# Statistics in the last block, five q, k, v steps in the sample's end, and other orders of work within a block

**Trace summary.** The page is one execution under the profiler, slowest core; times in us unless marked ns, Lnnn a source line. Parts: engine busy times, 40 slices in busy tenths (PEclk is TensorE's granted clock), DMA queues, the critical chain, the costliest instruction groups (busy, mean ns, idle before and its releaser), DMA issues.

```text
span 5325.6 us, 76502 instructions
## 1 busy us (share of the span) xinstructions
PE 4729.2 (89%) x20322; PEld 2297.3 (43%) x20322; DVE 3338.4 (63%) x5932; ACT 2960.7 (56%) x5262; POOL 1813.1 (34%) x2328
## 2 busy tenths in 40 slices
PE   5999789998799979999879987999987998799997
PEld 3333444444433344444443334444444333444443
DVE  4554678784455367878445536787844553788884
ACT  2444577774344457777434445777733443676773
POOL 2000355564200035556420013555532001355553
PEclk9999789999799978999979997999997999799998
DMA  2000000000000000000000000000000000000000
GB/s 89 0 0 0 3 17 14 28 14 27 37 0 0 0 3 17 14 28 15 27 37 0 0 0 3 17 14 28 15 30 33 0 0 0 5 15 18 23 21 32
DMA packets 35588, 82.80 MB, mean 16 GB/s; under 512 B 4641, under 2 KB 4865, under 8 KB 34305
## 3 DMA queue, kind: packets, MB, share of 16 engines
q1 hardware_dynamic: 35328, 79.91, 4.4%
HBM read 46.34 MB, written 25.17 MB: 13 GB/s over the span
## 4 chain that ended last, share of the span: by engine, by line
PE 68%; issue 12%; DVE 10%; ACT 6%; POOL 2%; DMA 1%; DVEq 0%; ACTq 0%; SPq 0%; POOLq 0%
PE ps L460 16%; PE ps L623 10%; PE ps L610 9%; PE ps L433 5%; PE ps L545 5%; PE ps L444 4%; PE ps L407 3%; PE ps L699 2%; PE ps L704 2%; DVE ps L1566 2%; PE ps L673 1%; POOL arena L1301 1%; PE ps L683 1%; DVE arena L1661 1%; PE ps L717 1%
## 5 line engine op out<-in xcount | busy, mean ns | idle before, releaser
L460 PE MATMUL ps<-arena 128*97 128x512 f32 x2048 | 1058.3, 600 | 45.1 <-ACT arena L1142 45.1
L1142 ACT ACTIVATE arena<-ps 128x512 f32<-128x512 f32 x1024 | 603.5, 596 | 833.7 <-PE ps L444 831.4
L1566 DVE SCALAR_TENSOR_TENSOR ps<-arena,vec,ps 128x512 f32<-128x512 f32 x1344 | 915.1, 746 | 60.0 <-ACT ps L1048 55.7
L1497 DVE TENSOR_REDUCE maxes<-ps 128x1 f32<-128x512 f32 x896 | 591.8, 686 | 441.5 <-PE ps L407 437.7
L1415 POOL TENSOR_TENSOR x_sample<-x_sample,arena 128x512 f32 x96 | 121.6, 1267 | 1658.3 <-ACT arena L1133 1658.3
L545 PE MATMUL ps<-x_sample,w_in 128*128 (+2 forms) x1344 | 631.6, 608 | 7.4 <-ACT arena L1034 7.4
L623 PE MATMUL ps<-arena,w_out 128*128 128x512 f32 x1152 | 521.7, 604 | 20.9 <-DVE arena L1906 20.9
L610 PE MATMUL ps<-x_sample,w_in 128*128 (+1 forms) x1152 | 526.6, 597 | 0.0
L1301 POOL TENSOR_TENSOR arena<-arena 128x384 f32<-128x384 f32 x256 | 281.8, 1101 | 700.7 <-ACT arena L866 700.7
L460 PEld LDWEIGHTS ps<-arena 128*97 128x97 f32 x2048 | 326.6, 165 | 368.2 <-ACT arena L1142 166.7
L1238 POOL TENSOR_TENSOR arena<-arena 128x512 f32<-128x512 f32 x256 | 331.8, 1296 | 424.1 <-ACT arena L1061 421.7
(11 more groups left out here) (203 smaller groups left out, 7522.9 us busy)
## 6 DMA issues: line engine op xcount, KB each, us to landing
out<-x_sample SPq DMA_DIRECT2D x96, 256.0 KB, 2.0
x_sample<-x SPq DMA_DIRECT2D x96, 256.0 KB, 3.1
w_in<-win SPq DMA_DIRECT2D x4, 2496.0 KB, 11.0
arena<-arena SPq DMA_DIRECT2D x64, 128.0 KB, 2.4
x_sample<-x SPq DMA_DIRECT2D x3, 2048.0 KB, 12.1
arena<-wproj SPq DMA_DIRECT2D x4, 576.0 KB, 4.6
w_out<-wout SPq DMA_DIRECT2D x1, 1152.0 KB, 18.7
kf<-consts SPq DMA_DIRECT2D x1, 619.0 KB, 17.1
```

Source lines behind the costliest of these rows:

```text
L460: mm = nc.tensor.matmul(ps[0:97, bass.ds(out_bank(qb), 1), :].rearrange("p a n -> p (a n)"), v_t[:, st - 1, :], p_sb[:, (st - 1) % 4, :], ...
L1142: nc.scalar.activation(p_sb[:, st % 4, :], ps[:, st % 2, :], ACT.Exp, scale=QK ** -0.5).then_inc(s["exps"], 1)
L1497: V.tensor_reduce(maxes[:, n // NB, n % NB:n % NB + 1], ps[:, 2 + n % 2, :], AX.X, ALU.max)\
L1566: ins = V.scalar_tensor_tensor(shaped(acc[:, t, :], ROWS, W) if last else bank, pre[:, t, dy:dy + ROWS, dx:dx + W], vec[:, V_CW + 9 * t + ...
```

**Starting point.**

| what | before |
|---|---|
| median of 3 runs | 5334.0 us (5326.71 to 5335.72) |
| the profiled execution: its time, its span | 5327.38 us, 5325.6 us |
| TensorE (PE) matmul busy | 4729.2 us, 89% |
| VectorE (DVE) busy | 3338.4 us, 63% |
| ScalarE (ACT) busy | 2960.7 us, 56% |
| GpSimd (POOL) busy | 1813.1 us, 34% |
| chain that ended last: PE, issue, DVE, ACT, POOL | 68%, 12%, 10%, 6%, 2% |
| mean granted TensorE clock | 0.937 |

**Reference program.**

```python
x = x + attention(gn(x))        # gn: statistics of 32 groups of channels
x = x + state_space(gn(x))

def attention(x):               # per sample
    xa, skip = x[:96], x[96:]
    xn = layernorm over the 96 channels of xa
    q, k, v = bn(w_qkv @ xn)    # 16, 16 and 96 rows
    out = softmax(q.T @ k / 4) applied to v
    return bn(w_proj @ relu(concat(out, skip)))

def state_space(u):
    z, xBC, dt = split(in_proj @ u)          # 768, 896 and 12 rows
    xBC = silu(conv3x3(xBC)); dt = softplus(dt + bias)
    y = chunked_scan(xBC, dt) + D * x        # 12 heads, state 64
    y = layernorm(y) * norm_w + norm_b
    return out_proj @ (y * z)
```

**Change tried.** At the sample's end: the next sample's last two column blocks are also loaded into a staging array, whose place is that of `pre`, `acc` once the convolutions are over. VectorE takes all statistics of the next sample in units 6 and 7 of block 7, and the group sums, roots and scales follow in its last unit. A third meeting point frees the arena, and q, k, v steps 0 to 4 of the next sample stand between the end stage's instructions; steps 5 to 10 follow in the loop of samples. The first sample's steps 0 to 4 stand ahead of the loop, and the last sample prepares a fifth one (zeros) that is not used. The first maxima of the scores, before taken from step 3 on, are taken in steps 5 to 10. The arrays of the arena are laid out anew, and the centring's bank is 7 instead of 0.

In the blocks: the step-size product is not accumulated over three input tiles, but its three parts go to rows 0, 32 and 64 of one bank, and a product with a matrix of ones sums them where a transpose stood. The order strings of all four engines differ. TensorE's loop over blocks 1 to 5 is unrolled.

```diff
-        MEETS = 2
+        MEETS = 3
+        K1 = 5
+        MAX_IN = {5: (0, 1), 6: (2,), 7: (3, 4), 8: (5,), 9: (6,), 10: (7,)}
...
+                    for m in range(CT):
+                        sp.dma_start(x_stage[:, i - (NB - 2), m, :],
+                                     src[(b + 1) * CT + m, :, bass.ds(i * TB, TB)]).then_inc(s["x_staged"], 16)
...
+        def prep_pe(pe, b, k):
+
+            if k < NB:
+                xvar_pe(pe, b, k)
+                qkv_pe(pe, b, k)
+            if k + 1 < NB:
+                if k >= K1:
+                    half = (k + 1) % 2
+                    pe.wait_ge(s[f"x_block{half}"], ONE + 16 * CT * (NB // 2) * b)
+                centre_pe(pe, b, k + 1)
...
-        PE_AT = ("s e0 a0 x e1 m1 e2 a1 d Z0",
-                 "e0 y x e1 w a6 Z1 e2",
-                 "s e0 y e1 a2 x Z2 e2 Z3 a3 w",
+        PE_AT = ("s e0 a0 e1 m1 x e2 a1 d Z0",
+                 "e0 x y e1 w a6 e2 Z1",
+                 "s e0 y e1 a2 Z2 x e2 Z3 a3 w",
...
-                mm = nc.tensor.matmul(ps[0:NH, it.bank("d"), :], w_dt[:, k, :], xs_[:, k, bass.ds((it.i + 1) * TB, TB)],
-                                      start=(k == 0), stop=(k == CT - 1))
+                mm = nc.tensor.matmul(ps[PART * k:PART * (k + 1), it.bank("d"), :], w_dt[:, k, :],
+                                      xs_[:, k, bass.ds((it.i + 1) * TB, TB)], start=True, stop=True)
...
-                with pe.Fori(1, NB - 2) as i:
+                b1 = pe.snap(b + 1)
+                for i in range(1, NB):
                     block_pe(pe, b, i)
-                block_pe(pe, b, NB - 2)
-                block_pe(pe, b, NB - 1)
                 G = b * NB + NB
                 it = Items(b, NB)
+                cen_bias_pe(pe, b1)
                 mean_pe(pe, it, G - 1)
-                pe.wait_ge(s["y_read"], ONE + NU * G)
-                variance_pe(pe, G - 1).then_inc(s["extra_mm"], 1)
-                for name in END[1:]:
-                    item_pe(pe, it, G, name)
-                meet(pe, b, 1)
+                all_there(pe, MEETS * b + 2)
+                first_centre_pe(pe, b1)
+                prep_pe(pe, b1, 0)
+                prep_pe(pe, b1, 1)
+                pj_wait(pe, it, "R")
+                variance_pe(pe, G - 1, it.bank("R"), 0).then_inc(s["extra_mm"], 1)
+                prep_pe(pe, b1, 2)
+                spread_root_pe(pe, it, G - 1)
+                prep_pe(pe, b1, 3)
+                out_pe(pe, it, 0)
+                out_pe(pe, it, 1)
+                prep_pe(pe, b1, 4)
+                out_pe(pe, it, 2)
+                arrive(pe)
...
-        DVE_AT = ("m x t",
-                  "c4 y w x t c6",
-                  "c5 x y c2 t w",
-                  "c5 x t y w",
-                  "c6 r f y x n0 t n1 w n2 n3 n4",
+        DVE_AT = ("m x t",
+                  "c4 x y w t c6",
+                  "c5 x y c2 w t",
+                  "x c5 t y w",
+                  "c6 r y f x n0 w n1 t n2 c3 n3 n4",
...
+                        if i == NB - 1 and u == NU - 2:
+                            for n in range(CT):
+                                x_stats_dve(dve, b, i - 2, n)
+                            for n in range(2 * CT):
+                                staged_stats_dve(dve, b, NB - 2 + n // CT, n % CT)
...
```

More of the change, by code:

```diff
@@ L66 @@
 K_M96 = K_EPS + 1
-NK = K_M96 + 1
+K_SUM = K_M96 + 1
+NK = K_SUM + NH
 B_ID, B_BIG, B_SEL = 0, 128, 256
@@ L81, in constants @@
     k[:, K_EPS] = 1e-5
+    for h in range(NH):
+        k[h:CT * PART:PART, K_SUM + h] = 1
     per = C // GROUPS
@@ L188, in program @@
         q_st, k_st = take(L, BF16), take(L, BF16)
-        v_t = shaped(take(32 * 97), 32, 97)
-        w_proj = shaped(take(CT * C), CT, C)
+        rec = take(TB)
+        at[0] = XT_ * (ROWS + 2) * WP
+        negmax = shaped(take(4 * KS), 4, KS)
+        rec_b = take(TB)
         wall_raw = take(P)[0:PD]
         bn_rows = shaped(take(4 * P), 4, P)
+        at[0] = XT_ * (ROWS + 2) * WP + XT_ * TB
+        v_t = shaped(take(32 * 97), 32, 97)
+        at[0] = XT_ * (ROWS + 2) * WP + 2 * XT_ * TB
+        p_sb = shaped(take(4 * TB), 4, TB)
+        cat = shaped(take(CT * TB), CT, TB)
+        proj_y = shaped(take(CT * TB), CT, TB)
+        nm_f, nm_h, nm_m = take(TB), take(TB, BF16), take(TB, BF16)
         xc = shaped(take(2 * TB), 2, TB)
@@ L291, in _ @@
                 sp.dma_start(w_in[:], win[:]).then_inc(s["win_loaded"], 16)
-                for n in range(MEETS - 1):
-                    meet(sp, b, n)
+                all_there(sp, MEETS * b)
+                meet(sp, b, 0)
                 def repeat_c(G):
@@ L327, in _, with gn_sums_pe @@
                     reload(sp.snap(G - 1), i - 1, (i - 1) % 2)
+                sp.wait_ge(s["conv_done"], ONE + VT * NB * b + VT * NB)
+                own(sp)
+                sp.wait_ge(s["tap_added"], ONE + len(TAPS) * NB * b + len(TAPS) * NB)
+                own(sp)
                 for i in (NB - 2, NB - 1):
-                    store(sp.snap(b * NB + i), i)
-                    reload(sp.snap(b * NB + i), i, i % 2)
-                meet(sp, b, MEETS - 1)
+                    for m in range(CT):
+                        sp.dma_start(x_stage[:, i - (NB - 2), m, :],
+                                     src[(b + 1) * CT + m, :, bass.ds(i * TB, TB)]).then_inc(s["x_staged"], 16)
+                arrive(sp)
+                store(sp.snap(b * NB + NB - 2), NB - 2)
+                reload(sp.snap(b * NB + NB - 2), NB - 2, 0)
+                all_there(sp, MEETS * b + 2)
+                store(sp.snap(b * NB + NB - 1), NB - 1)
+                reload(sp.snap(b * NB + NB - 1), NB - 1, 1)
+                arrive(sp)
             sp.wait_ge(s["stored"], ONE + 16 * B * CT * NB)
-        def gn_pe(pe, n):
+            for half in range(2):
+                sp.wait_ge(s[f"x_block{half}"], ONE + 16 * CT * (NB // 2) * B)
+        def gn_sums_pe(pe, n):
             pe.wait_ge(s["stats_ready"], ONE + n + 1)
@@ L392, in first_max_pe @@
                                  k_st[0:QR, u * TB:(u + 1) * TB], start=True, stop=True).then_inc(s["max_scores"], 1)
+        def prep_pe(pe, b, k):
[7 more added lines that the diff above has]
+                centre_pe(pe, b, k + 1)
+            firsts = MAX_IN.get(k, ())
+            for u in firsts[:1]:
+                first_max_pe(pe, b, u, 0)
+            if 0 <= k - 2 < NB:
+                turn_qk_pe(pe, b, k - 2)
+            for u in firsts[:1]:
+                first_max_pe(pe, b, u, 1)
+            for u in firsts[1:]:
+                first_max_pe(pe, b, u, 0)
+                first_max_pe(pe, b, u, 1)
         KT = L // P
@@ L725, in block_pe @@
             for u, names in enumerate(PE_AT):
+                if i == NB - 1 and u == NU:
+                    gn_sums_pe(pe, 2 * b + 2)
                 for name in names.split():
@@ L752, in _ @@
                              stop=True).then_inc(s["w_beta"], 1)
-            with pe.Fori(0, B) as b:
[L754 to L772, removed]
+            gn_pe(pe, 0)
+            cen_bias_pe(pe, 0)
+            first_centre_pe(pe, 0)
+            for k in range(K1):
+                prep_pe(pe, 0, k)
+            with pe.Fori(0, B) as b:
+                pe.wait_ge(s["out_read"], ONE + CT * NB * b)
+                for k in range(K1, NB + 3):
+                    prep_pe(pe, b, k)
+                all_there(pe, MEETS * b)
                 turn_pe(pe, b * NB, b * NB)
@@ L794, in beta_pe @@
                             if m == XT_ + NT:
-                                rows, w = NH, w_dt[:, k, :]
+                                rows, w = NH, w_dt[:, k, 0:NH]
                             else:
@@ L1095, in stack_act, with prep_act @@
             nc.scalar.copy(k_st[0:QR, u * TB:(u + 1) * TB], ps[0:QR, 5, :]).then_inc(s["qk_stacked"], 1)
+        def prep_act(act, b, k):
+            if k < NB:
+                std_act(act, b, k)
+            if 0 <= k - 1 < NB:
+                high_act(act, b, k - 1)
+            if k + 1 < NB:
+                xc_act(act, b, k + 1)
+            if 0 <= k - 2 < NB:
+                stack_act(act, b, k - 2)
         @block.scalar
@@ L1106, in _ @@
             act.wait_ge(s["vec_prepared"], ONE + 1)
-            with act.Fori(0, B) as b:
[L1108 to L1119, removed]
+            gn_act(act, 0)
+            act.wait_ge(s["cen_b_ready"], ONE + 1)
+            xc_act(act, 0, 0)
+            for k in range(K1):
+                prep_act(act, 0, k)
+            with act.Fori(0, B) as b:
+                for k in range(K1, NB + 3):
+                    prep_act(act, b, k)
+                all_there(act, MEETS * b)
                 def take_max(g):
@@ L1220, in _ @@
                 it = Items(b, NB)
-                for t in range(NT):
+                b1 = act.snap(b + 1)
+                gn_act(act, 2 * b + 2)
+                arrive(act)
+                all_there(act, MEETS * b + 2)
+                act.wait_ge(s["cen_b_ready"], ONE + b1 + 1)
```

(93 more changed lines are left out.)

143 lines of the change are left out of this document (79 added, 64 removed), and 16 rows, old and new, of tables (ACT_AT, PE_AT).

**After the run.** New time over old: 1.0024, so close to no change.

The kernel became slightly slower: 5342.44 us median of 9 runs (5337.77 to 5349.19) against 5330.15 us for the kernel before (5320.51 to 5335.72), a ratio of 1.0024 with a 95% interval of 1.0014 to 1.0033. The profiled execution has a span of 5338.6 us; before it was 5325.6 us.

The account below looks back on a forecast made before the run. The prediction held that a serial chain, not an engine, bounds the kernel where samples hand over. Handover -74 us, step-size product -25 and new orders -20 gave 5215 us, between 5140 and 5285 (faster by over 0.2%: 0.90).

Parts of the forecast that it names:

- the handover: Between samples: 31 us won at each of three handovers, less costs at the last and first sample; sum -74 us.
- the three-part step-size product: In each of 32 blocks: three parts may overlap, saving at most some 1.7 us a block; counted as 25 us.
- the new orders: Changed order of work in the engines: may bring 20 us, with either sign possible.
- The prediction's way to the other side: Tail steps each delay root and residuals 7 us, extra waits and orders (2 us a block) cost: about 5365 us; slower 0.06.
- the place lies where VectorE and waits share the chain: Step-size product in the blocks: its saving falls where VectorE and waits share the chain, so 25 us were counted.
- From the start of the last residual to step 5: At a handover: 55.6 us lie between the last residual and q, k, v step 5, before added costs are taken off.
- The end stage: Block 7's last product to last residual, 38 us: grows by 16 us with statistics and steps 0 to 4, so 40 won.
- Steps 5 to 10: The q, k, v steps left after the handover: carry eight maxima instead of six, about 6 us more.
- Block 7: Last block of a sample: has nine statistics more to take, about 3 us.
- The first sample: Start of the kernel: gains nothing from the handover and gets later maxima, 3 us lost.
- the last: Last sample: prepares a sample that does not exist and pays about 16 us.

**Why the prediction was wrong.**

The forecast was 5215 us, 5140 to 5285, a gain of some 2%; the kernel became 0.24% slower. All three terms of the sum failed. Put in one after the other, in this order, the handover changed the time by -29 us (forecast -74), the three-part step-size product by +8 (forecast -25, and the +8 are not clear of the noise), the new orders by +34 (forecast -20): together +13 instead of -119.

**The orders of work, forecast as -20 us, either sign: this is the main cause of the loss.** With the four order strings put back and all else of the change kept, the kernel takes 5303.9 us against 5325.9 us for the kernel before on the same chip, a gain of 0.39%; with the new orders it is a loss of 0.24%. The new orders so cost 0.63%, about 34 us. One line of VectorE's order makes three quarters of it: putting this line back alone brought 25 us, and changing it alone in the kernel before cost 32 us. In unit 4 it puts VectorE's product of decay and scores behind a scaling and the state's sum (and the step size's finish behind the taking of y, which was not tested apart). TensorE waits for that product (25.9 us in 24 waits over the whole span, 5.6 us before), and its granted clock stands at half for longer: for 246 us of blocks 0 to 6, before 150. The wait alone costs little: a block with the wait and the full clock has a period of 89.5 us, with the line put back, and so without the wait, 89.2; blocks in which the clock fell behind the wait took 90.0 and 91.3. With the line put back 205 us at half clock are left. Why the clock falls in one block and not in the next, with the same wait, is open. The prediction had the orders as a gain of 20 us with an open sign and gave no row for it. The step that failed is this term, put down without reading which instruction of VectorE releases TensorE in each unit and how long before it is needed. In unit 4 of one middle block, that product starts 1.95 us ahead of TensorE's first half of y in the kernel before, and 0.29 us behind its start in the changed one. The prediction's way to the other side had the new orders cost 2 us a block; blocks 0 to 6 lost 1.1 us each.

**The step-size product in three parts, forecast as -25 us.** The mechanism was right: its busy time on TensorE fell from 93.3 to 37.4 us, the three parts do overlap, while the products that turn and sum it rose from 13.3 to 33.6 us, which the prediction left out. What it is worth depends on the rest of the block. With the new orders, taking it out again cost 43 us. With the old orders, the kernel without it was no slower (0.9946 without, 0.9961 with it): of a middle block, the 1.6 us won in unit 0 and 1.1 us in unit 6 are lost in units 1, 2, 4 and 5. The prediction's remark that the place lies where VectorE and waits share the chain was the right doubt; the 25 us beside it took a half of the saving without showing which wait ends next. Part of the difference lies in the clock: with the new orders the blocks stood at half clock for 277 us without the three parts and 246 with them, with the old orders for 143 and 205. Why is not settled.

**The handover, forecast as -74 us, was mis-sized.** It is a gain, -14 us by the stages of the two traces and -29 us (0.9946) when it stands alone. Term by term, first handover:

- From the start of the last residual to step 5: 55.6 us were to vanish; 4.1 are left. In 3.5 of them TensorE takes the branch that ends its loop over the samples, which before fell into the time of the reload and the statistics.
- The end stage was to grow by 16 us; from the last transpose to the last residual it grew by 16.8. That is close, but the forecast gave no working for the 16, and with the old orders the same end grew by 20 to 24.
- Steps 5 to 10 were to take 6 us more for their two added sets of maxima. From step 5 to the first score they took 41.0 us, before 29.5: 11.5 more. The granted clock over this stretch is 0.62, where it was 0.76.
- Block 7 was to grow by 3 us; to its last transpose it grew by 8 (62.7 to 70.6). The statistics themselves take 5.4 us on VectorE, and they stand ahead of a gate for which TensorE then waits 4.7 us before it goes on at half clock. Moved one unit later, they brought 19 us over the four samples. With the old orders block 7 took 62.7 to 63.6 us, so this cost, too, hangs on the orders.

So a handover is worth 55.6 - 4.1 - 16.8 - 11.5 - 8 = 15 us, not 31. The first sample, which was to lose 3 us, loses 11.1 (its maxima too move to the later steps, but that this is the reason was not tested); the last, which prepares a sample that isn't there, loses 24.7 in block 7 and end, not 16.

The stretch from step 5 to the first score, after the change and before it (length, busy us of PE, PEld, DVE, ACT, POOL, granted clock):

```profile
1395.80:1436.80 41.00, 32.01 (x132) 18.75 (x132) 25.43 (x44) 11.78 (x27) 10.24 (x26) 0.62 0.26 97
```

```profile
1404.60:1434.10 29.50, 21.49 (x126) 12.91 (x124) 21.09 (x38) 11.82 (x28) 10.28 (x27) 0.76 0.00 1
```

Of the 11.5 us, 10.5 are busy time of TensorE, for nearly the same instructions (132 against 126 records), and 1.0 is idle time. By the two clocks, 31 of the 41.0 us were at half clock, and 14 of the 29.5 before; an estimate: 17 us more at half clock are worth up to 8.5 us. Step 5 starts at half clock, behind the 4.1 us without work (its first eight products take 1.86 us, before 0.99). That VectorE's two added maxima keep it low afterwards is plausible and was not tested.

**What was expected of the single changes was mostly too large.** The order line was priced at 62 us: 2.6 us of wait and lost clock, read from one block, times 24 blocks. It brought 25. The blocks are not alike: the wait is in all of them, but the clock fell for a different time in each, and in block 2 not at all. A later wait also shrinks when an earlier one grows: in the kernel before, the one middle block of sample 1 that has a longer unit 4 (8.3 us instead of 7.0) has a unit 6 of 13.9 us instead of 15.0, and is only 0.3 us longer. In the other direction, the line changed in the kernel before added 12.7 us of wait for that product and cost 32 us.

**What to carry to other kernels.**

When a change moves instructions within an engine that works in order, list for each engine that waits the instruction that releases it, and see how far the new order pushes that one: here one line of one engine's order was worth 25 to 32 us, as much as the whole handover. A wait that a trace shows is not its price, in either direction. Compare several blocks, with the granted clock of each, before the cost of one block is multiplied: the same wait of 1.08 us cost a block 0.3 us where the clock stayed at full, and 0.8 to 2.1 us where it fell. Work moved into idle time of a chain should be placed behind the instructions that another engine waits for, and the stage that it is taken from must be timed anew: here the remaining steps became 11.5 us longer.

**What the runs showed of the hardware that was not expected.**

The product of decay and scores, same shape and same operands, took 0.95 us in the kernel before and 1.60 us in the new place. GpSimd was at work beside it: a sum that ran when it started, and a product that started within it. GpSimd in the kernel after, in order of time:

```profile
2239.53 1.27 POOL L1339 TENSOR_TENSOR arena<-arena 128x512 f32<-128x512 f32 x1
2240.76 1.55 POOL L1382 TENSOR_TENSOR arena<-arena 128x384 f32<-128x384 f32 x1
```

VectorE's product stands from 2240.01 to 2241.61; 0.79 us of it run beside GpSimd's L1339, and the L1382 behind takes 1.55 us, where its counterpart L1281 before takes 0.83. In the kernel before, VectorE's product started first (2238.26 to 2239.21), and it was GpSimd's L1301, started within it, that took 1.48 us, where its counterpart L1402 after takes 1.00:

```profile
2238.58 1.48 POOL L1301 TENSOR_TENSOR arena<-arena 128x384 f32<-128x384 f32 x1 [1.37 <-ACT arena L866]
2240.03 0.83 POOL L1281 TENSOR_TENSOR arena<-arena 128x384 f32<-128x384 f32 x1
```

In all three cases the one that started later is longer, by somewhat less than the two overlap: 0.65 us for 0.79, 0.72 for 0.85, 0.48 for 0.63. The Trainium skill, page "SBUF — State Buffer", section "Who interferes with whom", states that a VectorE instruction with two inputs from the on-chip memory and a GpSimd instruction that reads it contend for a shared port pair, and that the later one waits for the whole of the earlier. These spans agree with it, but no run here moved GpSimd's work alone, so it is not shown that this made them longer.
